# Low parts of the chunks of the last but one feed-forward: GpSimd instead of VectorE

## The diff under test

GpSimd runs 15 powers in its loop, then the low parts of chunks 0 to 4 of batch 6, the last power, and the low parts of chunks 5 to 7. It counts them on a semaphore of its own, `low_ready`, for which the down multiplications of batch 6 and the GELUs of batch 7 now wait. VectorE loses its eight subtractions of batch 6; in front of those of batch 7, which it keeps, it waits for all eight and raises `h_split` by eight in one step.

```diff
+            def low(m):
+                pool.wait_ge(hh_ready, m + 1)
+                nc.gpsimd.tensor_tensor(h_last[:, 2 * m + 1, :], hf_last[:, m, :], h_last[:, 2 * m, :].bitcast(F32),
+                                        ALU.subtract).then_inc(low_ready, 1)
+
-            with pool.Fori(0, 2 * NB) as k:
+            with pool.Fori(0, 2 * NB - 1) as k:
                 power(k + 1)
+            for m in range(5):
+                low(m)
+            power(2 * NB)
+            for m in range(5, HC):
+                low(m)
...
             def down_last(p, m, to):
-                pe.wait_ge(h_split, HC * p + m + 1)
+                if p == NB - 2:
+                    pe.wait_ge(low_ready, m + 1)
+                else:
+                    pe.wait_ge(h_split, HC * p + m + 1)
...
                 if p == NB - 1:
-                    act.wait_ge(h_split, HC * (p - 1) + m + 1)
+                    act.wait_ge(low_ready, m + 1)
...
             statistics(y_last, range(2))
-            low(n - 1, 0)
             take_o(n, 1, bank[1], y_last)
             dve.wait_ge(o_taken, 2 * n + 2)
             statistics(y_last, range(2, ST))
             variances()
-            low(n - 1, 1)
-            low(n - 1, 2)
             scale(xn2_last, y_last, 2 * NB, xn2_ready)
-            low(n - 1, 3)
-            low(n - 1, 4)
             for c in range(CT):
                 split_y(n, c, bank[c])
-            for m in range(5, HC):
-                low(n - 1, m)
+            dve.wait_ge(low_ready, HC)
+            nc.vector.memset(dve_idle, 0.0).then_inc(h_split, HC)
             low(n, 0)
             low(n, 1)
             output(n - 1)
```

More of the change, by code:

```diff
@@ L135, in layer @@
         up_ready, gelu_done, h_split, h_used = sem("up_ready"), sem("gelu_done"), sem("h_split"), sem("h_used")
-        hh_ready, half_ready = sem("hh_ready"), sem("half_ready")
+        hh_ready, low_ready, half_ready = sem("hh_ready"), sem("low_ready"), sem("half_ready")
         f_ready, f_taken, out_ready = sem("f_ready"), sem("f_taken"), sem("out_ready")
```

## What the kernel has to compute

```python
x = x + attn(layernorm(x), ctx, mask)          # softmax(q k / 4 + mask) v, then Wo
h = gelu(layernorm(x) @ sign(w1).T * alpha1 + b1)
x = x + (h @ sign(w2).T * alpha2 + b2)         # alpha = mean |w| per output row
```

## Baseline

| | before |
|---|---|
| time, median of 3 runs (lowest to highest) | 748.53 us (747.69 to 750.26) |
| the profiled execution, its time and its span | 750.35 us, 748.6 us |
| PE matmul busy | 731.0 us (98%) |
| ScalarE busy | 597.8 us (80%) |
| VectorE busy | 467.4 us (62%) |
| GpSimd busy | 16.9 us (2%), 21 instructions |

### One profiled run, no edit

One profiled execution on the slowest core, in us unless ns is written; L12 is line 12 of the kernel. 1 busy time (PEld: TensorE's weight loads), 2 busy tenths in 40 slices (PEclk: granted clock), 3 DMA queues, 4 the chain that ended last, 5 costly groups with the idle time before them and its releaser, 6 DMA issues.

```text
span 748.6 us, 16443 instructions
## 1 busy us (share of the span) xinstructions
PE 731.0 (98%) x6106; PEld 350.6 (47%) x6106; DVE 467.4 (62%) x936; ACT 597.8 (80%) x679; POOL 16.9 (2%) x21
## 2 busy tenths in 40 slices
PE   9998999999999999999999999999999999999996
PEld 6532343374334733356333653337433473333485
DVE  4551486467854687447775478646785468655876
ACT  3597798968998599985999679896899869999963
POOL 0000000000000000000000000000000000000000
PEclk9999999999999999999999999999999999999998
DMA  8995498335981378623894238923597037871001
GB/s 270 162 222 132 108 206 156 95 57 148 183 176 33 51 189 184 131 56 82 167 188 124 48 123 172 153 92 56 140 199 165 1 55 185 173 178 57 1 1 60
DMA packets 42195, 93.23 MB, mean 125 GB/s; under 512 B 10928, under 2 KB 23728, under 8 KB 38832
## 3 DMA queue, kind: packets, MB, share of 16 engines
q1 hardware_dynamic: 42032, 92.52, 56.6%
q10 hardware_dynamic: 128, 0.26, 0.3%
HBM read 38.21 MB, written 4.19 MB: 57 GB/s over the span
## 4 chain that ended last, share of the span: by engine, by line
issue 95%; PE 3%; DVE 1%; POOL 0%; POOLq 0%
PE slot L405 1%; PE bank L427 1%; PE slot L427 1%; POOL rstd L289 0%; DVE ctx_s L947 0%; DVE ctx_s L1099 0%; DVE ctx_s L1110 0%; POOLq L291 0%; PE bank L358 0%; POOLq L289 0%; DVE flag L1297 0%; POOL minus_half L284 0%; DVE small L1295 0%; POOLq L1391 0%
## 5 line engine op out<-in xcount | busy, mean ns | idle before, releaser
L791 ACT ACTIVATE probs<-slot 128x1024 f32<-128x1024 f32 x512 | 483.3, 1030 | 48.1 <-PE slot L381 45.5
L392 PE MATMUL bank<-probs,v_aug 128*32 128x512 f32 x2048 | 255.1, 598 | 0.1
L381 PE MATMUL slot<-q_stack,k_stack 64*128 64x512 f32 x1024 | 178.9, 438 | 6.9 <-ACT probs L791 5.1
L381 PEld LDWEIGHTS slot<-q_stack,k_stack 64*128 64x128 f32 x1024 | 82.8, 184 | 161.4 <-ACT probs L791 131.5
L392 PEld LDWEIGHTS bank<-probs,v_aug 128*32 128x32 f32 x2048 | 55.6, 109 | 96.9 <-issue 73.5
L405 PE MATMUL slot<-x_parts,w_sign 128*128 128x512 f32 x256 | 72.1, 414 | 0.0
L341 PE MATMUL bank<-wv,ctx_s 128*32 128x256 f32 x1024 | 67.6, 383 | 0.0
L802 ACT ACTIVATE hf<-slot,b_s,alpha 128x512 f32<-128x512 f32 x48 | 36.6, 776 | 30.7 <-DVE h_parts L1083 28.3
L405 PEld LDWEIGHTS slot<-x_parts,w_sign 128*128 128x128 f32 x256 | 45.8, 188 | 14.6 <-issue 7.4
L416 PEld LDWEIGHTS slot<-w_sign,h_parts 128*128 128x128 f32 x384 | 50.1, 188 | 4.9 <-DVE h_parts L1083 2.2
L416 PE MATMUL slot<-w_sign,h_parts 128*128 128x256 f32 x384 | 52.0, 283 | 0.0
(11 more groups left out here) (130 smaller groups left out, 592.4 us busy)
## 6 DMA issues: line engine op xcount, KB each, us to landing
k_stack<-k_split SPq DMA_DIRECT2D x200, 128.0 KB, 4.7
q_stack<-q_split SPq DMA_DIRECT2D x252, 64.0 KB, 2.8
stage<-in_mask SPq DMA_DIRECT2D x16, 512.0 KB, 4.6
xnT<-in_mask SPq DMA_DIRECT2D x16, 512.0 KB, 5.7
ctx_s<-in_ctx_t SPq DMA_DIRECT2D x7, 1024.0 KB, 5.1
k_stack<-k_split SPq DMA_DIRECT2D x112, 64.0 KB, 2.3
xn<-in_x SPq DMA_DIRECT2D x9, 512.0 KB, 3.6
y<-in_x SPq DMA_DIRECT2D x7, 512.0 KB, 4.7
```

The source lines that it names most:

```text
L381: done = nc.tensor.matmul(slot_of(e, last)[:, a * S:(a + 1) * S], k_stack[ROWS * a:ROWS * (a + 1), p, kc * P:(kc + 1) * P], q_stack[ROWS * ...
L392: last = nc.tensor.matmul(bank[g % 2][32 * h:32 * h + 32, :], v_aug[:, kc, g % 2, (g // 2) * GH + h, :], probs[:, e % 8, (h % 2) * S:(h % ...
L791: nc.scalar.activation(probs[:, e % 8, :], slot_of(e, last)[:], ACT.Exp, scale=SCALE).then_inc(exp_done, 1)
```

## A guess before measuring

The tail was taken as bound by TensorE, with batch 7's second layernorm chain behind its gap. VectorE's delay of 2.5 us less 0.94 slack, +1.56, minus 0.37 for the power gave +1.2 us: 749.7 us, range 747.7 to 752.0.

## Measured

Run time went up by 0.91%.

The changed kernel takes 755.25 us (753.37 to 757.16 over 6 runs) where the kernel before takes 748.43 us (747.36 to 750.26): a ratio of 1.0091, interval 1.0067 to 1.0115. That is 6.8 us slower.

A forecast was written before the change was run, and what follows sets the result against it.

The forecast's parts named there:

- its sum (+1.2 us): Tail: VectorE's delay beyond its slack, +1.56 us, less the power's gain, 0.37 us, giving 749.7 us.
- second half of the output projection later, for VectorE's normalisation: Tail, last heads: five VectorE instructions each wait half a GpSimd piece, 2.5 us, less 0.94 us slack: +1.56 us.
- the power of GpSimd: Batch 7's second layernorm: 1.38 us beside two VectorE subtractions, about 1.01 us otherwise; alone it gives back 0.37 us.
- the wait for the low part: Tail: TensorE waited 0.73 us for a VectorE subtraction; removing this only makes it wait for the scaled rows instead.
- five normalising instructions: Last heads, 707.25 to 712.04 us: VectorE instructions reading two tiles each, on which GpSimd's first four or five pieces fall.
- The strongest way to be slower: Normalisation of the last heads: each of five instructions waits a whole 1.0 us piece; 5.0 - 0.94 - 0.37 = +3.7 us, 752.2 us.
- where 2.5 was estimated: Normalisation of the last heads: VectorE comes 2.5 us later if each of five instructions waits for half a piece.
- 0.94 us of slack: Last heads: VectorE's normalisation ends at 712.04 us, TensorE takes its result at 712.98 us.
- the 1.0 us that was taken: GpSimd's time for a piece, assumed between VectorE's 0.65 us and something above the power's 1.01 us; no row showed one.
- The rival that fell: Tail, posed with the experiments: pieces of 1.31 us, about 0.65 on VectorE, come late for engines waiting on `low_ready`.
- the half on two inputs: Skill's SBUF page, as the prediction quoted it: two-operand operations of GpSimd and VectorE exclude each other for a whole instruction.

## Looking back

### Why the prediction was wrong

The changed kernel is 6.8 us slower, 755.25 us against 748.43, and the prediction was 749.7 us, with 752.0 as its upper end. The direction of its sum (+1.2 us) was right, but it left out the larger part of the loss.

**The main cause.** GpSimd's subtractions held up VectorE's instructions that read two tiles of SBUF (the on-chip memory of both engines), and those of the layernorm's scale: each one that met a subtraction ended just behind the end of one. The last three subtractions, which GpSimd begins right behind its power, fall on VectorE's scale of the second layernorm, on which TensorE's transposes and all that follows depend. Three of the four scale instructions each ended 0.15 us behind the end of a subtraction (they took 1.35 us in place of 0.41), and the scale took 4.22 us instead of 1.38. With GpSimd made to wait for the end of the scale, and nothing else altered, the scale took 1.39 us and the kernel 750.12 us, and its last stretch (the tail of the next paragraph) was 4.40 us shorter.

**The sum, as measured in the tail.** The tail goes from VectorE's copy of the last attention result to its last instruction: 38.83 us in the kernel before and 44.93 in the changed one.

| part | predicted | measured |
|---|---|---|
| second half of the output projection later, for VectorE's normalisation | +1.56 | 10.72 - 8.65 = +2.07 |
| the power of GpSimd | -0.37 | 1.01 - 1.38 = -0.37 |
| the scale | 0 | 4.22 - 1.38 = +2.84 |
| TensorE at a lower clock behind its gap | 0 | +1.56 |
| sum | +1.2 | +6.10 |

The last row of the parts is what is left between the start of the transposes (4.54 us later in the tail) and the start of TensorE's first up multiplication for the feed-forward of batch 7 (6.10 us later); from there to the end both tails take 20.32 us. The remaining 0.7 us of the 6.8 lies inside the interval of the ratio, which in time is about 5.0 to 8.6 us.

**The step that failed.** The prediction said that with the wait for the low part gone "TensorE only reaches the transposes earlier and then waits for the scaled rows", and counted only five normalising instructions as exposed to GpSimd. It asked which VectorE instructions read two tiles, and so passed over the scale, which reads one tile and two columns of scalars; and it did not place the last three subtractions, though the change puts them straight behind the power, exactly where the scale starts. The same hindrance at the place where the chain has no slack cost 2.84 us and, through the gap that it opened, 1.56 us more. The strongest way to be slower that the prediction gave, 752.2 us, left the scale out too: it let each of the five wait for a whole subtraction, 5.0 us in all, where they became 2.97 us longer.

**The normalisation: right mechanism, size a little off.** Four of the five instructions became longer, by 0.89, 0.47, 1.02 and 0.59 us, together 2.97 us where 2.5 was estimated; 0.94 us of slack went first, as the prediction had it. The subtraction takes 1.31 us on GpSimd, not the 1.0 us that was taken. With GpSimd held back until the heads were normalised, these instructions had their old times and the projection started at 8.65 us of the tail, as in the kernel before; that kernel, with the scale still hindered, took 753.06 us.

**The clock.** With TensorE idle for 3.57 us its granted clock fell to 0.51 in the stretch behind the gap, and the transposes took 1.97 us instead of 1.09, the down multiplications of the two chunks behind them 2.93 instead of 2.14. With idle multiplications in the gap the clock stayed at 1.00 and the two were at 1.09 and 2.15 us, though the scale still took 4.24 us; the tail was 1.54 us shorter. After a gap of 0.73 us, in the kernel with the scale freed, nothing of the kind was seen.

**The rival that fell.** That GpSimd's results, at 1.31 us each, are simply too late for the engines that wait on them is not the cause: the trace of the changed kernel shows no engine waiting for one of them, and subtractions that began 1.5 us later made it faster. With the subtractions kept off both the normalisation and the scale the tail was 39.30 us: 0.37 us of it gained by the power, and about 0.84 us lost to subtractions that now did come late. So even with these meetings gone the change has next to nothing to win here: the kernel took 750.76 us, which its runs don't tell from the kernel before.

The Trainium skill states the rule in its page "SBUF — State Buffer" (Who interferes with whom): an instruction of VectorE with two inputs in SBUF, or one such as `tensor_scalar` in a mode that uses both of its ports, and a GpSimd instruction that reads SBUF exclude each other for the whole instruction. The trace agrees on the outcome, with 1.35 us for a scale instruction beside a subtraction of 1.31; in which mode the scale ran no run here shows. The prediction quoted the half on two inputs and did not apply the half on `tensor_scalar`.

### What to carry to other kernels

Before moving elementwise work from VectorE to GpSimd, lay the new GpSimd instructions on the time line of VectorE and ask of every VectorE instruction beneath them whether it reads two tiles of SBUF or is a `tensor_scalar` from SBUF to SBUF; each such meeting made VectorE's instruction 0.5 to 1.0 us longer here, beside subtractions of 1.3 us, on whatever chain VectorE carries. Work that has no hurry on GpSimd can be put behind the hot stretch with one wait, which here gave back 4.4 of 6.1 us. And a gap in front of TensorE can cost more than its length: behind the 3.57 us here its first work ran at half the clock, behind a gap of 0.73 us it did not.

### What the runs showed of the hardware that was not expected

- A queue of GpSimd subtractions and a queue of VectorE instructions alternate one for one: of four scale instructions beside three subtractions three took 1345 to 1357 ns and the last 403, and beside five subtractions all four took 1344 to 1357 ns (5.16 us in place of 1.38). The subtractions beside the scale took 1.28 to 1.32 us, hardly more than the 1.27 to 1.30 us of those kept off both the normalisation and the scale, so the scale's instruction seems to get in at the seam between two of them; that was not tried by itself. Beside the normalisation three of the five subtractions became longer, 1.38 to 1.47 us.
- VectorE's instructions with a single tile as input and no scalar columns that ran beside subtractions were not touched: the second reciprocal of the normalisation took 1.75 us in the midst of GpSimd's subtractions, as before, and the shuffle 0.45 us where it took 0.44. Nor was an addition of two tiles of which one lies in PSUM: with the subtractions held back behind the normalisation, one took 0.69 us in the midst of a subtraction, as without.
- The hindrance works the other way too: GpSimd's power over four columns took 1.38 us beside two subtractions of VectorE, and 1.01 us fifteen times elsewhere and with the subtractions gone.
- A subtraction of 128x512 float32 took 1.28 to 1.47 us on GpSimd (median 1.31), about twice VectorE's 0.65 to 0.69.
- A fall of TensorE's granted clock can shift a whole trace: in the kernel before, an early gap of 2.15 us was followed by 0.57 from 68 to 72 us, and after the change a gap of 1.50 us at the same place by 1.00, which made about 1.7 of the 2.90 us by which the two tails are shifted.
